# A two-layer gated cross-attention kernel: a second pair of masks for GpSimd, an earlier memset, and two normalisations in one block

## The chip, the cores and the metric

The kernel runs on one core of a Trainium2 chip. The metric is the device time of one execution in microseconds (us); less is better. The core has five engines that work side by side: TensorE (PE, with its weight loads as PEld), VectorE (DVE), ScalarE (ACT), GpSimd (POOL) and SyncE (SP, which issues DMAs). Each engine takes its own instructions strictly in the order in which they stand in its program, and waits on semaphores that others raise.

## What is computed

The reference is two layers of a gated cross-attention model: 16 batches of 56 tokens, 128 channels, 16 heads of 8 channels, and a context of 1500 rows for each batch.

```
x = x + tanh(g_xattn[0]) * xattn0(norm(x), ctx, ctx, bias)
x = x + tanh(g_ffn[0])   * ffn0(norm(x))      # layernorm, self-attention, layernorm, 8 experts
x = x + tanh(g_xattn[1]) * xattn1(norm(x), ctx, ctx, mask)
x = x + tanh(g_ffn[1])   * bitlinear_ffn(norm(x))

norm(x) = (x - mean) / sqrt(var + eps)
xattn:   softmax(q k^T / sqrt(8) + bias) v Wo          # layer 0: a bias for each context row
         scores = where(mask == 0, -1e9, scores)       # layer 1: a 56 x 1500 mask instead
ffn0:    h = norm(y) * s1 + b1, with y = norm(x)       # a norm of a norm
```

## The kernel before

Four stages follow each other, with a barrier of all engines between them: `cross_attention(0)`, `feed_forward`, `cross_attention(1)` and `bitnet`. Inside a stage the work is cut into blocks; a block ends when every engine has come to its end. Nothing schedules the instructions: each engine's program is written out by hand, and only that order and the semaphores decide.

**Cross-attention.** A loop (`batches`) runs over the 16 batches, two in a turn (`body(t, u, nxt, nxt2)`), the last two written out behind it. The 1500 context rows are 12 tiles (`kt`) of 125. For each tile TensorE makes the scores (`scores`, L540), ScalarE takes their exponent from PSUM into a slot of `prob` (`exps`, L674), and TensorE multiplies four tiles at a time with the values (`products`, L563; a "quad" is tiles 0 to 3, 4 to 7, 8 to 11). Scores run `LAG` = 4 tiles ahead of the products, so that in steps 8 to 11 of batch b the scores and exponents of tiles 0 to 3 of the next batch are made. In between TensorE makes the next batch's values (L489) and the keys of the batch after it (`keys`, L483, in steps 5, 6 and 7). ScalarE copies each third of the keys out (`high`, L661), VectorE then makes their low part (`low`, L764), takes the largest key (`bound`, L769 and L772), and later the rows that are subtracted from the scores (`shifts`, L783 to L787). `judge` (L798, L800) decides whether a batch needs an exact maximum; in these data it doesn't. `finish` (L853 to L866) takes a batch's result out of PSUM and divides; after its second instruction it raises `pv_read`, for which TensorE's first quad of the next batch waits, since that overwrites the same bank.

**The mask of layer 1.** There the exponents are multiplied by `keep` (1 or 0) for two tiles at a time, in place: 125 partitions x 1792 numbers, both inputs in SBUF. Of the six pairs of a batch VectorE does five (`mask` at L846: 0/1, 2/3, 4/5, 6/7, 10/11) and GpSimd one (`mask` at L1025: 8/9; `POOLED` holds its tiles). VectorE's order at the end of a batch's turn is: the pair 10/11 of this batch, the pairs 0/1 and 2/3 of the next, `shifts`, `finish`. `products` waits for the masks by the counts `keep_done` (VectorE) and `pooled_done` (GpSimd).

**The start.** SP loads x, then the key bias, then the weights. VectorE waits for the bias and takes its largest and smallest value for each batch (L410, L411) ahead of the first normalisation; GpSimd reduces these over the partitions (L382) and then sets the value buffer `v_sb` to ones (L385, 3456 numbers in each of 125 partitions). ScalarE starts when x is there, loads the table for tanh, then that for the square root. In the next block GpSimd sets rows of `ks` to ones (L1016) before TensorE's first scores.

**Ahead of the self-attention** two blocks `normalise("n1", ...)` and `normalise("n2", ...)` stand one behind the other: the first writes norm(x) into y, the second takes statistics of y and writes norm(y), which TensorE turns and ScalarE scales into `hT`.

Of the kernel before, what the change touches and what calls it, by code (L numbers as in the profile page):

```python
# [41 lines left out]
LAG = 4  # L42
NP = 8
POOLED = (8, 9)
# [30 lines left out]
def program(nc, a, out):  # L75
    ctx = ExitStack()
    with ctx:
# [160 lines left out]


        def cross_attention(L):  # L240
            own = ExitStack()
            with own:
# [103 lines left out]
                else:  # L346
                    def sp_first(sp):
                        sp.dma_start(x[:, :, :], a["x"]).then_inc(x_in, 16)
                        sp.dma_start(key_bias[:, :, :], a["bias"]).then_inc(bias_in, 16)
                        for dst, src in soon:  # L350
                            sp.dma_start(dst, src).then_inc(soon_in, 16)
                        for dst, src in loads[:6]:
                            sp.dma_start(dst, src).then_inc(weights_in, 16)
                        sp.wait_ge(soon_in, 16 * len(soon))
# [12 lines left out]
                    def pool_first(pool):  # L367
# [13 lines left out]
                        pool.wait_ge(halfway, 2)  # L381
                        pool.partition_all_reduce(ext_all[:, :, :].rearrange("p a b -> p (a b)"),  # L382
                                                  ext[:, :, :].rearrange("p a b -> p (a b)"), 128,
                                                  RMAX).then_inc(ext_red, 1)
# [5 lines left out]
                    def dve_first(dve):  # L390
# [3 lines left out]
                        for p in range(2):  # L394
# [12 lines left out]
                        nc.vector.tensor_tensor(pair_sel[:, 1:2], pair_sel[:, 1:2], row17[:, :], ALU.add)  # L407
                        dve.wait_ge(spaces, 1)
# [4 lines left out]
                        dve.wait_ge(x_in, 16)  # L413

                    normalise("n0", x, y)(first={"sp": sp_first, "act": act_first, "pool": pool_first,
                                                 "pe": pe_first, "dve": dve_first})

                with nc.Block() as block:
# [59 lines left out]
                    def _(pe):  # L478
# [66 lines left out]
                        def products(n, p, quad):  # L545
# [214 lines left out]
                    def _(dve):  # L760
# [239 lines left out]
                    def _(pool):  # L1000
# [12 lines left out]
                        if not masked:  # L1013

                            for p in range(2):
# [4 lines left out]
                        def mask(n, p):  # L1020

                            kt = POOLED[0]
# [765 lines left out]
        def feed_forward():  # L1788
            with ExitStack() as own:
# [3 lines left out]
                normalise("n1", x, y)(transposed=False)  # L1793
                normalise("n2", y, h_nat)(affine=(cols["ln1s"], cols["ln1b"]))
# [58 lines left out]
```

## Time and profile before

| | |
|---|---|
| three runs | 899.53 us median (898.13 to 901.15) |
| the profiled execution | 903.75 us, of which 902.0 us is the span from its first to its last instruction |
| mean granted TensorE clock | 0.912 of full speed |
| busy in the span | PE 752.7 us (83%), PEld 583.9 (65%), DVE 592.3 (66%), ACT 536.8 (60%), POOL 120.1 (13%) |

The loop of layer 0 lies at about 40 to 328 us, the feed-forward stage at 336 to 510, the loop of layer 1 at 543 to 849, the last stage behind it. In a row of the timeline the first two numbers are start and length in us; `x3` means that three instructions were merged into the row, and its length is that of the three; in brackets stands how long the engine had been idle before, and who ended that.

### The profile page before, as it was taken

What the parts mean: (1) busy time and instruction counts of PE and PEld (TensorE: products, weight loads), DVE (VectorE), ACT (ScalarE), POOL (GpSimd) and SP (SyncE); (2) the same over time, 40 slices, a digit from 0 to 9 for tenths busy, and PEclk for the clock granted to TensorE, in tenths of its full rate; (3) what the DMA queues carried; (4) which work ended last, traced back from release to release, by engine and by line L of the source; (5) the groups of instructions that cost most, each with busy time, mean ns of one, the idle gap of its engine ahead of it and who ended that gap; (6) DMA issues with size and microseconds to landing.
All of it is one profiled execution on the core that took longest, in us unless ns stands there. A gap on an engine that the chain in (4) does not pass through costs nothing. (4 is left out here: it accounts for less than half of the span.)

```text
span 902.0 us, 26071 instructions
## 1 busy us (share of the span) xinstructions
PE 752.7 (83%) x9891; PEld 583.9 (65%) x9892; DVE 592.3 (66%) x1163; ACT 536.8 (60%) x744; POOL 120.1 (13%) x68
## 2 busy tenths in 40 slices
PE   3788999999999865676999688999999999998624
PEld 1476788778777753355566446777777777777513
DVE  6554455555555334883445586888888888888586
ACT  2775776677667633343322257778877788777122
POOL 5100000000000001910000001111221112211150
PEclk9999999999999996556899889999999999999665
DMA  3787577767875600001011247777567775672000
GB/s 122 158 195 162 137 170 177 195 141 176 190 180 137 137 8 15 1 1 35 19 47 35 75 104 159 170 189 169 137 154 177 187 166 137 162 173 45 1 24 21
DMA packets 34710, 105.66 MB, mean 117 GB/s; under 512 B 11443, under 2 KB 17584, under 8 KB 34664
## 3 DMA queue, kind: packets, MB, share of 16 engines
q1 hardware_dynamic: 29768, 80.46, 40.3%
q10 hardware_dynamic: 4896, 24.58, 8.9%
q8 instruction: 29, 0.48, 0.2%
q14 instruction: 17, 0.14, 0.1%
HBM read 30.59 MB, written 0.46 MB: 34 GB/s over the span
## 5 line engine op out<-in xcount | busy, mean ns | idle before, releaser
L540 PE MATMUL scores_ps<-qs,ks 128*125 128x224 f32 x1536 | 282.0, 310 | 23.0 <-ACT L_prob L674 18.5
L540 PEld LDWEIGHTS scores_ps<-qs,ks 128*125 128x125 f32 x1536 | 201.7, 189 | 88.4 <-issue 43.6
L674 ACT ACTIVATE L_prob<-scores_ps,L_key_bias 125x896 f32<-125x896 f32 x192 | 187.2, 1010 | 79.6 <-PE scores_ps L540 79.6
L674 ACT ACTIVATE L_prob<-scores_ps 125x896 f32<-125x896 f32 x192 | 172.8, 918 | 60.4 <-PE scores_ps L540 60.3
L563 PE MATMUL low_ps<-L_prob,v_sb 125*18 125x112 f32 (+1 forms) x6144 | 169.2, 262 | 15.9 <-DVE L_prob L846 13.3
L846 DVE TENSOR_TENSOR L_prob<-L_prob,keep 125x1792 f32<-125x1792 f32 x80 | 163.2, 2072 | 6.7 <-ACT L_prob L674 5.3
L563 PEld LDWEIGHTS low_ps<-L_prob,v_sb 125*18 125x18 f32 (+1 forms) x6144 | 144.5, 100 | 28.4 <-DVE L_prob L846 16.1
L489 PE MATMUL low_ps<-wvT_sb,ctx_sb 128*125 128x128 f32 x768 | 120.1, 281 | 0.0
L483 PE MATMUL low_ps<-ctx_sb,wkT_sb 128*128 128x500 f32 x192 | 106.2, 645 | 15.5 <-DMA ctx_sb<-ctxT 6.4
L1025 POOL TENSOR_TENSOR L_prob<-L_prob,keep 125x1792 f32<-125x1792 f32 x16 | 64.7, 4042 | 344.4 <-ACT L_prob L674 344.4
L489 PEld LDWEIGHTS low_ps<-wvT_sb,ctx_sb 128*125 128x125 f32 x768 | 98.3, 188 | 11.5 <-issue 11.5
L871 DVE COPY v_sb<-low_ps 125x512 f32<-125x512 f32 x45 | 31.2, 693 | 58.3 <-PE low_ps L489 55.5
L764 DVE SCALAR_TENSOR_TENSOR k_low<-low_ps,k_high 128x500 fp32r<-128x500 f32 x48 | 32.6, 679 | 44.4 <-ACT k_high L663 44.3
L764 DVE SCALAR_TENSOR_TENSOR k_low<-low_ps,bk_sb,k_high 128x500 fp32r<-128x500 f32 x48 | 35.2, 734 | 26.9 <-ACT k_high L661 26.9
L1496 PE MATMUL scores_ps<-hT,moe_w 128*128 128x448 f32 x128 | 52.2, 564 | 0.7 <-PEq L1387 0.7
L769 DVE TENSOR_REDUCE L_kmax<-k_high 128x1 f32<-128x1500 f32 x30 | 51.1, 1705 | 0.0
L483 PEld LDWEIGHTS low_ps<-ctx_sb,wkT_sb 128*128 128x128 f32 x192 | 32.8, 208 | 27.3 <-issue 11.0
L1525 ACT ACTIVATE moe_act_a<-scores_ps 128x448 f32<-128x448 f32 x32 | 17.4, 544 | 51.9 <-PE scores_ps L1496 51.9
L1114 POOL MEMSET sa_future<- 56x56 f32 x1 | 0.1, 143 | 323.5 <-POOLq L171 323.5
L1540 DVE TENSOR_TENSOR moe_hid<-moe_act_a,scores_ps 128x448 f32<-128x448 f32 x32 | 19.9, 621 | 34.2 <-ACT moe_act_a L1525 34.2
L1496 PEld LDWEIGHTS scores_ps<-hT,moe_w 128*128 128x128 f32 x128 | 23.4, 198 | 25.3 <-issue 17.1
L661 ACT ACTIVATE k_high<-low_ps,bk_sb 128x500 fp32r<-128x500 f32 x48 | 32.7, 681 | 9.7 <-PE low_ps L483 9.7
(265 smaller groups left out, 759.2 us busy)
## 6 DMA issues: line engine op xcount, KB each, us to landing
ks<-k_high SPq DMA_DIRECT2D x256, 187.5 KB, 3.9
ctx_sb<-ctxT ACTq DMA_DIRECT2D x32, 750.0 KB, 7.5
ks<-k_low SPq DMA_DIRECT2D x128, 187.5 KB, 7.5
moe_w<-w SPq DMA_DIRECT2D x24, 128.0 KB, 2.2
qs<-L_sh_hi SPq DMA_DIRECT2D x32, 3.5 KB, 5.5
qs<-L_sh_lo SPq DMA_DIRECT2D x32, 3.5 KB, 5.7
x_sb<-x SPq DMA_DIRECT2D x1, 448.0 KB
out<-x_sb SPq DMA_DIRECT2D x1, 448.0 KB
```

The costliest lines, as they stand in the source:

```text
L483: nc.tensor.matmul(banks[c][:, 0:KC], wkT[:, :], ctx_sb[:, p, KC * c:KC * c + KC], start=True, stop=True).then_inc(k_proj, 1)
L489: last = nc.tensor.matmul(banks[c][0:KT, D * j:D * j + D], ctx_sb[:, p, KT * kt:KT * kt + KT], wvT[:, :], start=True, stop=True)
L540: last = nc.tensor.matmul(scores_ps[0:KT, kt % 2, g // 2, GC * (g % 2):GC * (g % 2) + GC], ks[p][:, g, KT * kt:KT * kt + KT], qs[p][:, g, ...
L563: last = nc.tensor.matmul(out_bank[GD * g:GD * g + m, 2 * S * r:2 * S * r + 2 * S], v_flat[:, p, at:at + m], prob[:, slot_of(p, kt), h:h + ...
L661: nc.scalar.activation(dst, src, ACT.Identity, bias=cols["bk1"][:, :]).then_inc(kh_done, 1)
L674: nc.scalar.activation(prob[:, slot_of(p, kt), :, :].rearrange("k (a h) s -> k a (h s)", a=2), scores_ps[0:KT, kt % 2, :, 0:2 * GC], ACT.E ...
L764: nc.vector.scalar_tensor_tensor(k_low[:, p, cc], banks[c][:, 0:KC], cols["bk1"][:, :] if masked else 0.0, k_high[:, p, cc].bitcast(F32), ...
L769: nc.vector.tensor_reduce(kmax[:, :], k_high[:, p, :].bitcast(F32), AX.X, ALU.max, apply_absolute_value=True).then_inc(kmax_done, 1)
L846: nc.vector.tensor_tensor(two, two, keep[:, kt:kt + 2, :].unsqueeze(2) .broadcast_to([KT, 2, H, S]), ALU.mult).then_inc(keep_done, 1)
L871: nc.vector.tensor_copy(v_sb[:, p, VC * c:VC * c + VC, :, 0:TW // 2].rearrange("k t g d -> k (t g) d"), banks[c][0:KT, 0:VC * D].rearrange ...
L1025: nc.gpsimd.tensor_tensor(two, two, keep[:, kt:kt + 2, :].unsqueeze(2) .broadcast_to([KT, 2, H, S]), ALU.mult).then_inc(pooled_done, 1)
L1496: last = nc.tensor.matmul(scores_ps[:, i % 2, k, 0:HALF], w12[:, p, k, 128 * hh:128 * hh + 128], hT[:, HALF * hf:HALF * hf + HALF], start= ...
```

## The change

Three edits, independent of each other.

1. **Masks of layer 1.** GpSimd now does two pairs in each batch, 0/1 and 8/9; VectorE does four. In GpSimd's program the mask 8/9 of batch b stands first and the mask 0/1 of batch b+1 right behind it; the mask 0/1 of batch 0 stands ahead of the loop. `products` waits for other counts.
2. **Start.** GpSimd's memset of `v_sb` now follows its small constants directly. The key bias is loaded behind the three first weights; VectorE's two reductions of it stand behind the first normalisation; GpSimd's reduction over the partitions moves into the next block, ahead of the memsets of `ks`.
3. **Two normalisations.** `normalise_twice` does both in one block. The second takes no statistics of y: its variance is worked out as var * r * r from the first (`r` is the reciprocal root), and its mean is taken as zero.

```
-POOLED = (8, 9)
+POOLED = (0, 8)
+MASKED_BY = {0: (1, 1), 1: (3, 1), 2: (4, 2)}
...
 def products(n, p, quad):
-    pairs = (NKT - len(POOLED)) // 2
-    pe.wait_ge(keep_done, n * pairs + min(QUAD * (quad + 1) // 2, pairs))
-    if QUAD * (quad + 1) > POOLED[0]:
-        pe.wait_ge(pooled_done, n + 1)
+    kept, pooled = MASKED_BY[quad]
+    pe.wait_ge(keep_done, n * 4 + kept)
+    if quad != 1:
+        pe.wait_ge(pooled_done, n * 2 + pooled)
...
 # VectorE, layer 1
-    for kt in range(0, LAG, 2):
-        mask(0, 0, kt)
+    mask(0, 0, 2)
...
-    if masked and kt % 2 and (kt + LAG) % NKT not in POOLED:
+    if masked and kt % 2 and (kt + LAG - 1) % NKT not in POOLED:
...
 # GpSimd
+    pool.partition_all_reduce(ext_all, ext, 128, RMAX).then_inc(ext_red, 1)
+    pool.wait_ge(ext_red, 1)
     for p in range(2):
         pool.memset(ks[p][96:128, :, :].bitcast(F32), 1.0).then_inc(ks_ones, 1)
...
+    if masked:
+        mask(0, 0, POOLED[0])
     def body(t, u, nxt, nxt2):
         if nxt:
             exact(after(t, u, 1)[0])
         if masked:
-            mask(t * 2 + u, u)
+            mask(t * 2 + u, u, POOLED[1])
+        if masked and nxt:
+            mask(after(t, u, 1)[0], 1 - u, POOLED[0])
...
+def normalise_twice(src, once, twice, affine):   # VectorE's part, waits left out
+    for t in range(TT): bn_stats(stats[t], src[t])
+    for t in range(TT): bn_aggr(mv[t], stats[t])
+    ve = var + LN_EPS                             # ScalarE: std = sqrt(ve)
+    r0 = reciprocal(std); newton(r0, r1, r1b, ve)     # four small instructions
+    v2 = r1 * r1; v2 = v2 * var; v2 = v2 + LN_EPS # ScalarE: std2 = sqrt(v2)
+    for t in range(TT): once[t] = (src[t] - mean) * r1[t]
+    q0 = reciprocal(std2); newton(q0, both, q1, v2)
+    for t in range(TT): twice[t] = once[t] * both[t]
...
-normalise("n1", x, y)(transposed=False)
-normalise("n2", y, h_nat)(affine=(cols["ln1s"], cols["ln1b"]))
+normalise_twice(x, y, h_nat, (cols["ln1s"], cols["ln1b"]))
```

VectorE, layer 1, the end of a turn before: the masks 0/1 and 2/3 of the next batch, then the shifts and the first rows of `finish`.

```order
L844 ISA
L846 TENSOR_TENSOR L_prob<-L_prob,keep 125x1792
L844 REGISTER_ALU
L846 TENSOR_TENSOR L_prob<-L_prob,keep 125x1792
L783 TENSOR_SCALAR L_sh_hi<-low_ps 16x56
L785 TENSOR_REDUCE L_cmax<-low_ps 16x1
L786 ISA
L787 SCALAR_TENSOR_TENSOR L_sh_lo<-low_ps,L_sh_hi 16x56
L790 REGISTER_ALU
L853 TENSOR_SCALAR L_o_other<-low_ps,pair_sel 128x112
L855 ISA
L856 SCALAR_TENSOR_TENSOR L_o_sum<-low_ps,pair_sel,L_o_other 128x112
```

The same place now; the one mask left is that of tiles 2/3.

```order
L914 ISA
L916 TENSOR_TENSOR L_prob<-L_prob,keep 125x1792
L853 TENSOR_SCALAR L_sh_hi<-low_ps 16x56
L855 TENSOR_REDUCE L_cmax<-low_ps 16x1
L856 ISA
L857 SCALAR_TENSOR_TENSOR L_sh_lo<-low_ps,L_sh_hi 16x56
L860 REGISTER_ALU
L923 TENSOR_SCALAR L_o_other<-low_ps,pair_sel 128x112
L925 ISA
L926 SCALAR_TENSOR_TENSOR L_o_sum<-low_ps,pair_sel,L_o_other 128x112
```

One mask left VectorE's queue ahead of the shifts and `finish`; these still stand behind the mask of 2/3.

GpSimd, layer 1, the end of a turn before: one mask, then the next batch's look at the flag.

```order
L1023 ISA
L1025 ISA
L1025 TENSOR_TENSOR L_prob<-L_prob,keep 125x1792
L1002 REGISTER_ALU
L1004 TENSOR_LOAD L_flag
```

And now, the masks of 8/9 and of the next batch's 0/1.

```order
L1095 ISA
L1097 ISA
L1097 TENSOR_TENSOR L_prob<-L_prob,keep 125x1792
L1095 ISA
L1097 TENSOR_TENSOR L_prob<-L_prob,keep 125x1792
L1071 REGISTER_ALU
L1073 TENSOR_LOAD L_flag
```

The second mask follows the first with nothing between them but register work.

GpSimd at the start, before: constants, the reduction over partitions (L382), the memset of `v_sb`, the end of the block, the memsets of `ks`.

```order
L379 AFFINE_SELECT headsel<-headsel 128x16
L382 ISA
L382 ISA L_ext_all<-L_ext 128x32
L385 MEMSET v_sb 125x3456
L171 UNCONDITIONAL_BRANCH
L999 UNCONDITIONAL_BRANCH
L1016 MEMSET ks 32x6000 x2
```

And now.

```order
L451 AFFINE_SELECT headsel<-headsel 128x16
L453 MEMSET v_sb 125x3456
L172 UNCONDITIONAL_BRANCH
L1068 UNCONDITIONAL_BRANCH
L1083 ISA
L1083 ISA L_ext_all<-L_ext 128x32
L1089 MEMSET ks 32x6000 x2
```

The memset no longer stands behind the reduction, which moved across the block's end.

## Rows read from the trace of the kernel before

**Rows 1.** Windows: stretch, us, busy PE, PEld, DVE, ACT, POOL; PE clock, DMA share, GB/s.
```profile
600.00:700.00 100.00, 93.15 (x1467) 76.04 (x1466) 88.47 (x110) 78.82 (x116) 20.47 (x6) 1.00 0.73 168
```

**Rows 2.** TensorE's groups by line, 563 to 840 us: what its products wait for.
```profile
L563 PE MATMUL low_ps<-L_prob,v_sb 125*18 125x112 f32 (+1 forms) x2880 | 79.2, 262 | 10.1 <-DVE L_prob L846 9.5 <-issue 0.6
```

**Rows 3.** Timeline of one batch's turn in layer 1 (one of 14 alike).
```profile
729.50 0.74 DVE L764 SCALAR_TENSOR_TENSOR k_low<-low_ps,bk_sb,k_high 128x500 fp32r<-128x500 f32 x1 [0.63 <-ACT k_high L661]
...
731.00 3.49 ACT L674 ACTIVATE L_prob<-scores_ps 125x896 f32<-125x896 f32 x4 [0.73 <-PE scores_ps L540]
...
732.18 5.89 DVE L846 TENSOR_TENSOR L_prob<-L_prob,keep 125x1792 f32<-125x1792 f32 x3
...
734.25 1.73 PE L563 MATMUL low_ps<-L_prob,v_sb 125*18 125x112 f32 x64 [0.71 <-DVE L_prob L846]
...
737.98 0.20 DVE L783 TENSOR_SCALAR L_sh_hi<-low_ps 16x56 fp32r<-16x56 f32 x1
...
739.43 0.01 DVE L860 LOAD_MASK_SELECT L_o_tot<-L_o_sum  x1 [0.15 <-DVE L_o_sum L856]
...
739.95 0.30 PE L563 MATMUL low_ps<-L_prob,v_sb 125*32 125x112 f32 x4
```

**Rows 4.** The masks by tile: ns min/median/max, first and last start, forms.
```profile
L846 DVE TENSOR_TENSOR L_prob<-L_prob,keep x80: 2003/2018/4464, 543.1 to 838.7; 125x1792 f32<-125x1792 f32 x80
L1025 POOL TENSOR_TENSOR L_prob<-L_prob,keep x16: 3997/4032/4243, 557.0 to 837.0; 125x1792 f32<-125x1792 f32 x16
```

**Rows 5.** Timeline, the last two batches: masks of both engines at the same time.
```profile
820.26 4.00 POOL L1025 TENSOR_TENSOR L_prob<-L_prob,keep 125x1792 f32<-125x1792 f32 x1 [14.11 <-ACT L_prob L674]
...
822.18 3.96 DVE L846 TENSOR_TENSOR L_prob<-L_prob,keep 125x1792 f32<-125x1792 f32 x1 [2.07 <-ACT L_prob L674]
...
833.45 3.95 DVE L846 TENSOR_TENSOR L_prob<-L_prob,keep 125x1792 f32<-125x1792 f32 x2
...
837.01 4.24 POOL L1025 TENSOR_TENSOR L_prob<-L_prob,keep 125x1792 f32<-125x1792 f32 x1 [12.75 <-ACT L_prob L674]
...
838.67 4.46 DVE L846 TENSOR_TENSOR L_prob<-L_prob,keep 125x1792 f32<-125x1792 f32 x1 [1.27 <-ACT L_prob L674]
```

**Rows 6.** Timeline, self-attention: a GpSimd instruction and a VectorE multiplication that meet.
```profile
364.35 5.31 POOL L1139 TENSOR_SCALAR mask_f<-mask_i 56x1500 f32<-56x1500 int32 x1
...
368.03 1.35 DVE L1331 TENSOR_TENSOR sa_p<-sa_p,sa_row_inv 128x896 f32<-128x896 f32 x1
...
380.81 1.10 DVE L1331 TENSOR_TENSOR sa_p<-sa_p,sa_row_inv 128x896 f32<-128x896 f32 x1
```

**Rows 7.** Layer 1's first batch: TensorE waits for a load (timeline).
```profile
554.31 1.11 PE L483 MATMUL low_ps<-ctx_sb,wkT_sb 128*128 128x500 f32 x2 [2.70 <-DMA ctx_sb<-ctxT]
```

**Rows 8.** Windows (columns as in rows 1), one microsecond soon after that wait.
```profile
556.00:557.00 1.00, 1.00 (x3) 0.40 (x2) 0.74 (x1) 1.00 (x3) 0.00 (x0) 0.50 0.00 0
```

**Rows 9.** Timeline of the start.
```profile
7.28 1.28 ACT L216 ACT_TABLE_LOAD   x1
...
9.17 3.06 POOL L385 MEMSET v_sb<- 125x3456 f32 x1
...
9.45 2.80 DVE L201 TENSOR_SCALAR n0r<-n0r 128x7 f32<-128x7 f32 x1
...
15.70 10.13 POOL L1016 MEMSET ks<- 32x6000 f32 x2 [3.47 <-POOLq L171]
...
36.99 1.42 PE L540 MATMUL scores_ps<-qs,ks 128*125 128x224 f32 x8
```

**Rows 10.** Timeline of the two normalisations ahead of the self-attention.
```profile
339.46 0.17 DVE L197 TENSOR_TENSOR n1r<-n1r 128x7 f32<-128x7 f32 x1
...
340.27 1.88 DVE L206 TENSOR_SCALAR y_sb<-x_sb,n1mv,n1r 128x128 f32<-128x128 f32 x7
...
344.88 0.20 DVE L194 RECIPROCAL n2r<-n2std 128x7 f32<-128x7 f32 x1 [0.27 <-ACT n2std L216]
...
345.92 1.89 DVE L206 TENSOR_SCALAR oP<-y_sb,n2mv,n2r 128x128 f32<-128x128 f32 x7
```

More of the change, by code:

```diff
@@ L237, in normalise, with _, then, newton @@
             return phase
+        def normalise_twice(src, once, twice, affine):
+            with ExitStack() as own:
+                stats = sb("nt_stats", [128, TT, 6], F32, own)
+                mv = sb("nt_mv", [128, TT, 2], F32, own)
+                std, ve, r0, r1, r1b, v2, q0, q1 = (sb("nt_" + n, [128, TT], F32, own)
+                                                   for n in ("std", "ve", "r0", "r1", "r1b", "v2", "q0", "q1"))
+                std2, both = (sb("nt_" + n, [128, TT], F32, own) for n in ("std2", "both"))
+                dv, root, normed, turned, small = (sem("nt_" + n, own)
+                                                   for n in ("dv", "root", "normed", "turned", "small"))
+                with nc.Block() as block:
+                    @block.vector
+                    def _(dve):
+                        steps = 0
+                        def then(last):
+                            nonlocal steps
+                            steps += 1
+                            last.then_inc(small, 1)
+                            dve.wait_ge(small, steps)
+                        def newton(r, out, tmp, var):
+                            then(nc.vector.tensor_tensor(tmp[:, :], r[:, :], r[:, :], ALU.mult))
+                            then(nc.vector.tensor_tensor(tmp[:, :], tmp[:, :], var[:, :], ALU.mult))
+                            then(nc.vector.tensor_scalar(tmp[:, :], tmp[:, :], -0.5, 1.5, ALU.mult, ALU.add))
+                            then(nc.vector.tensor_tensor(out[:, :], tmp[:, :], r[:, :], ALU.mult))
+                        for t in range(TT):
+                            nc.vector.bn_stats(stats[:, t, :], src[:, t, :]).then_inc(dv, 1)
+                        for t in range(TT):
+                            dve.wait_ge(dv, t + 1)
+                            nc.vector.bn_aggr(mv[:, t, :], stats[:, t, :]).then_inc(dv, 1)
+                        dve.wait_ge(dv, 2 * TT)
+                        nc.vector.tensor_scalar(ve[:, :], mv[:, :, 1], LN_EPS, None, ALU.add).then_inc(dv, 1)
+                        dve.wait_ge(root, 1)
+                        then(nc.vector.reciprocal(r0[:, :], std[:, :]))
+                        newton(r0, r1, r1b, ve)
+                        then(nc.vector.tensor_tensor(v2[:, :], r1[:, :], r1[:, :], ALU.mult))
+                        then(nc.vector.tensor_tensor(v2[:, :], v2[:, :], mv[:, :, 1], ALU.mult))
+                        nc.vector.tensor_scalar(v2[:, :], v2[:, :], LN_EPS, None, ALU.add).then_inc(dv, 1)
+                        for t in range(TT):
+                            nc.vector.tensor_scalar(once[:, t, :], src[:, t, :], mv[:, t, 0:1], r1[:, t:t + 1],
+                                                    ALU.subtract, ALU.mult).then_inc(dv, 1)
+                        dve.wait_ge(root, 2)
+                        then(nc.vector.reciprocal(q0[:, :], std2[:, :]))
+                        newton(q0, both, q1, v2)
+                        for t in range(TT):
+                            dve.wait_ge(dv, 2 * TT + 3 + t)
+                            nc.vector.tensor_scalar(twice[:, t, :], once[:, t, :], both[:, t:t + 1], None,
+                                                    ALU.mult).then_inc(normed, 1)
+                    @block.scalar
+                    def _(act):
+                        act.wait_ge(dv, 2 * TT + 1)
+                        nc.scalar.activation(std[:, :], ve[:, :], ACT.Sqrt).then_inc(root, 1)
+                        act.wait_ge(dv, 2 * TT + 2)
+                        nc.scalar.activation(std2[:, :], v2[:, :], ACT.Sqrt).then_inc(root, 1)
+                        for c, (lo, hi) in enumerate(((0, 4), (4, TT))):
+                            act.wait_ge(turned, hi)
+                            nc.scalar.activation(hT[:, 128 * lo:128 * hi], proj_ps[:, c, 0:128 * (hi - lo)],
+                                                 ACT.Identity, scale=affine[0][:, :], bias=affine[1][:, :])
+                    @block.tensor
+                    def _(pe):
+                        for t in range(TT):
+                            pe.wait_ge(normed, t + 1)
+                            nc.tensor.transpose(proj_ps[:, t // 4, 128 * (t % 4):128 * (t % 4) + 128],
+                                                twice[:, t, :], ident[:, :]).then_inc(turned, 1)
@@ L407, in dve_first, with dve_last @@
                         nc.vector.tensor_tensor(pair_sel[:, 1:2], pair_sel[:, 1:2], row17[:, :], ALU.add)
+                        dve.wait_ge(x_in, 16)
+                    def dve_last(dve):
                         dve.wait_ge(spaces, 1)
@@ L1018, in _, with mask @@
                         exact(0)
-                        def mask(n, p):
-                            kt = POOLED[0]
+                        def mask(n, p, kt):
                             pool.wait_ge(exp_done, n * NKT + (kt + 2))
```

12 lines of the change are left out of this document (5 added, 7 removed).

## The prediction

> **What bounds the kernel now.** I read the windows first, then TensorE's groups in the loop of layer 1, then one turn of that loop on the timeline, and last the places where GpSimd and VectorE work at the same time. In the windows the loop shows TensorE at 93% and VectorE at 88% of the time, at full granted clock [rows 1]: TensorE sets the pace and VectorE is not far behind. What TensorE still waits for there is 10.1 us over the loop ahead of its products, 9.5 of it for VectorE's masks [rows 2]. So a reader may expect that taking a 2.02 us mask [rows 4] from VectorE in each batch gives back some of these 10 us. The timeline has to tell which mask it is that TensorE waits for, and where the new GpSimd mask falls.
>
> **How a turn hangs together** [rows 3]. The wait, 0.71 us at 734.25, is ahead of a batch's last quad and is for the pair 10/11. That mask is the first of the three that start at 732.18 and ends at 732.18 + 2.02 = 734.20. It starts when it does because VectorE's order puts it behind the largest key, that behind the third `low` at 729.50, and there VectorE itself had stood idle for 0.63 us for ScalarE's copy of the keys, which TensorE makes. The masks 0/1 and 2/3 of the next batch come only after it. Taking 0/1 off VectorE therefore leaves this wait as it is.
>
> **The third edit first: two normalisations in one block.** The first one's output starts at 340.27, the second one's at 345.92, so the second costs 5.65 us [rows 10]. In the new block these stand between the same two points: three small instructions for the variance; they go at the pace of the four Newton steps, (340.27 - 339.46) / 4 = 0.20 each, so 0.61. Then the seven scalings, 1.88, during which ScalarE takes its second root. Then the reciprocal and four Newton steps, 345.92 - 344.88 = 1.04. Sum 3.53, gain **2.1 us**. Behind it everything is unchanged and starts that much earlier. The bounds are 1.8 (should the second reciprocal wait for the root) and 2.4.
>
> **The second edit: the start** [rows 9]. A VectorE instruction on 7 numbers (L201) takes 2.80 us there; its like takes 0.17 [rows 10]. It starts at 9.45, while GpSimd's memset of the value buffer runs from 9.17 to 12.23, and ends at 12.25: it was held for the memset's length. Put behind the constants, the memset is over long before. Gain 2.80 - 0.17 = **2.63 us**. The two reductions of the bias that leave VectorE's way gain nothing more: the square root needs ScalarE's table, which is loaded only at 7.28 + 1.28 = 8.56, and by then VectorE's statistics are ready in either order. What the edit moves in its place: GpSimd's reduction over the partitions now runs ahead of the memsets of `ks`. Those end at 15.70 + 10.13 = 25.83 and TensorE needs them at 36.99, so a few microseconds more are hidden by 11 us. Were that cover gone, each microsecond of the reduction would count. Bounds 2.3 to 3.3.
>
> **The first edit: GpSimd's second mask.** Its own price is seen: 4.03 us, and GpSimd has the time, being busy for 20% of the loop [rows 1, 4]. What decides is what else then runs. The trace has two places where both engines have such a mask [rows 5]. VectorE's mask at 822.18 takes 3.96 in place of 2.02; GpSimd's had started at 820.26 and ended at 824.26, and VectorE's ended 1.88 later. VectorE's at 838.67 takes 4.46; GpSimd's ended at 841.25 and VectorE's again 1.88 after that. And GpSimd's, asked for at 837.01 while VectorE's second mask ran until 833.45 + 3.95 = 837.40, ended 3.85 after that moment. So the two don't run side by side: whichever starts second stands still until the first is through.
>
> Now the order in a turn [rows 3]. The exponents of tiles 0 to 3 are the four from 731.00, 0.87 apart, so 0/1 is ready for GpSimd at 732.74. VectorE's mask 10/11 has been running since 732.18, so GpSimd gets in at 734.20 and is through at 734.20 + 3.85 = 738.05. VectorE's next mask, 2/3, is ready at 734.49, just behind GpSimd's start. It is held, and ends at 738.05 + 1.88 = 739.93. Before, with both masks on VectorE, it ended at 732.18 + 5.89 = 738.07. VectorE has one mask less and is **1.86 us later**.
>
> Queued behind this mask on VectorE are the shifts (737.98) and `finish`. The latter raises `pv_read` just before 739.43, and TensorE's first quad of the next batch, at 739.95, waits for that. Moved by 1.86 us, `pv_read` comes at about 741.29, and TensorE stands for 741.3 - 739.95 = **1.35 us**. Nothing takes this up later in the turn: the next keys, ScalarE's copies and with them the next mask 10/11 all follow from TensorE's order behind this quad, so they slide by the same 1.35. VectorE's remaining 0.5 us of delay goes into its idle time ahead of the keys (0.63). The next turn then looks the same, and pays again.
>
> How often: for the first quads of batches 1 to 14, 14 x 1.35 = 18.9 us. In the last batch there is no later work to hide behind; there the mask 2/3, and later 10/11, each stand behind a GpSimd mask, and the tail ends later by one such delay, about 1.9. The first batch costs nothing: TensorE waits 2.70 us for a load that was issued earlier [rows 7], and this covers it; without that cover it would cost one more delay. Together **+20.8 us**. The bounds of one turn: if GpSimd's run counts with its usual 4.03 in place of 3.85, 1.55; if `pv_read` comes 0.3 us earlier in `finish` than I read it, 1.05. That is 15 to 24 us with the tail. Below it lies only another order of the two engines (rivals).
>
> A row speaks against the whole hold: in the self-attention a VectorE multiplication of two SBUF inputs took 1.35 at 368.03, where its like takes 1.10, though a GpSimd instruction ran from 364.35 to 369.66 [rows 6]. VectorE got in before GpSimd's end there. The Trainium skill (SBUF — State Buffer, section "Who interferes with whom") says that a VectorE instruction with two SBUF inputs and a GpSimd instruction that reads SBUF exclude each other for the whole of the one that began. By it the multiplication would have stood until 369.66; row 368.03 doesn't agree, the two rows of masks do. By the rule the sum stands as it is; by row 368.03 the hold would be 0.25 and the sum would be that of the first rival. I take the masks' rows, which are the same instruction pair with the same shapes.
>
> **The sum.** Against the profiled execution: 903.75 - 2.1 - 2.6 + 20.8 = 919.9 us. That execution is 4.22 us above the median of the three runs; I take the difference, +16.1, onto the median: 899.53 + 16.1 = **915.6 us**.
>
> **The rivals.**
> - *The mask leaves VectorE and holds nobody* (faster). For it: GpSimd is idle, and row 368.03. Against it: both meetings of these two masks. Then the loop keeps its pace, since the 0.71 stays: 899.53 - 4.7 = 894.8. Should the waits of [rows 2] go too, down to 885. It decides whether VectorE's mask of 2/3 takes 2 or 5 us.
> - *VectorE goes first* (no change). GpSimd's mask, waiting since 732.74, might not get in at 734.20, and VectorE's 2/3 would run from 734.49 to 736.5. GpSimd's would then end at 736.5 + 3.85 = 740.35, 0.4 us after TensorE wanted it at 739.95: 14 x 0.45 = 6.3, with the tail some 7, so 899.53 - 4.7 + 7 = 902. For it: the gap is 0.3 us. Against it: at 837.40 GpSimd took over at once.
> - *The longer gap costs clock* (slower still). After TensorE's wait of 2.70 us the granted clock is 0.50, the lower of its two levels, 1.2 GHz, for some microseconds [rows 7, 8]. If the new gap of 1.35 did so for 3 us of each turn, 14 x 1.5 = 21 more: 937. Against it: the clock stays at 1.00 with gaps of 0.71 in each turn [rows 1, 3].
> - *The change doesn't do what it says*: for the mask that is the first forecast, where VectorE gives up work and yet ends later.
>
> **How the numbers follow.** My forecast 0.77, nobody held 0.10, VectorE first 0.08, clock 0.05. A measurement can tell about 0.3% here, which is 896.8 to 902.2. Faster is the first rival, 0.10. Within 0.3% is most of the second and a little of a forecast whose hold is short, 0.08. Slower is the rest, 0.82. The forecast's own range is 910 to 921. The range that should hold 8 times in 10 reaches further to both sides, over the second rival at 902 and part of the way to the clock's 937, 901 to 924; left out are the first rival below and most of the clock above.
>
> **What would show it.** In the profile of the changed kernel: L201's counterpart at 0.17 and TensorE's first keys about 2.6 us earlier; 3.5 us between the two sets of seven scalings; GpSimd's 0/1 masks at 5 to 5.5 us, standing first and then running; VectorE's 2/3 masks at some 5 us; TensorE's first quads idle by about 1.3 us, released by VectorE's `finish`; turns longer by as much. The prediction is wrong if VectorE's 2/3 masks take 2 us, if GpSimd gets in only behind them, or if the clock in the loop falls below 1.00.

## The result and the profile after

The changed kernel takes 927.85 us (median of 4 runs, 924.41 to 931.84), the kernel before 900.34 us beside it: ratio 1.0301, 95% interval 1.0267 to 1.0334. The prediction was 915.6 with a range of 901 to 924. The direction is right, the size is not: the time is 12 us above the forecast. Ratios and intervals, here and below, are taken from the fast runs alone and medians from all runs, so a ratio need not be that of the two medians beside it. The profiled execution took 929.56 us with a span of 927.7. Cut at points that both kernels have (VectorE's `finish` of a batch, the first statistics of a normalisation), the two traces compare so:

| stretch (us) | before | after | difference | predicted |
|---|---|---|---|---|
| start to the first `finish` of layer 0 | 62.33 | 63.83 | +1.50 | -2.6 |
| to the normalisations' statistics | 274.50 | 274.17 | -0.33 | 0 |
| to the statistics ahead of the experts | 80.69 | 79.11 | -1.58 | -2.1 |
| to the first `finish` of layer 1 | 151.96 | 153.55 | +1.59 | 0 |
| to the last `finish` of layer 1 | 276.97 | 299.62 | +22.65 | +20.8 |
| to the end | 55.55 | 57.42 | +1.87 | 0 |
| span | 902.0 | 927.7 | +25.7 | +16.1 |

Two rows carry most of the miss. The loop lost 1.9 us more than predicted, and at the start a gain of 2.6 became a loss of 1.5. The +1.87 at the end stands where the change does nothing; in the ten profiled executions of the experiments below this stretch took 54.1 to 57.4 us, so it needs no cause in the change. Of the +1.59, 0.7 lie ahead of layer 1's first masks (in the experts and in the start of the stage) and 0.9 in layer 1's first batch, for which I had counted no delay; whether that is the masks' or chance stays open (in the ten this stretch took 148.3 to 151.6, the most in the run with the masks' edit alone). The +1.50 at the start is one execution against one, too: the experiments below show that the gain is gone, not that 1.5 us are lost.

**The loop.** The window that answers to [rows 1] (same columns), TensorE's group that answers to [rows 2], and the masks by tile as in [rows 4]:

```profile
600.00:700.00 100.00, 86.29 (x1364) 70.11 (x1363) 88.90 (x100) 72.83 (x108) 45.15 (x10) 1.00 0.66 154
```

```profile
L633 PE MATMUL low_ps<-L_prob,v_sb 125*18 125x112 f32 (+1 forms) x2816 | 78.1, 263 | 33.2 <-DVEq L929 21.1 <-DVE L_prob L916 10.1 <-issue 2.0
```

```profile
L1097 POOL TENSOR_TENSOR L_prob<-L_prob,keep x32: 3998/4048/5387, 543.4 to 859.7; 125x1792 f32<-125x1792 f32 x32
```

The clock stays at 1.00. VectorE has lost 16 of 80 masks and is busy for 88.9% of the time, as before. TensorE's old wait for VectorE's masks is still there (10.1 us), and 21.1 us stand beside it for L929, the signal `pv_read` in `finish`. One turn, to be read beside [rows 3]:

```profile
705.23 2.02 DVE L916 TENSOR_TENSOR L_prob<-L_prob,keep 125x1792 f32<-125x1792 f32 x1
...
705.86 5.27 POOL L1097 TENSOR_TENSOR L_prob<-L_prob,keep 125x1792 f32<-125x1792 f32 x1 [1.51 <-ACT L_prob L744]
...
707.38 1.73 PE L633 MATMUL low_ps<-L_prob,v_sb 125*18 125x112 f32 x64 [0.79 <-DVE L_prob L916]
707.57 5.43 DVE L916 TENSOR_TENSOR L_prob<-L_prob,keep 125x1792 f32<-125x1792 f32 x1 [0.33 <-ACT L_prob L744]
...
714.38 0.01 DVE L930 LOAD_MASK_SELECT L_o_tot<-L_o_sum  x1 [0.15 <-DVE L_o_sum L926]
...
714.62 1.63 PE L633 MATMUL low_ps<-L_prob,v_sb 125*32 125x112 f32 x58 [1.48 <-DVEq L929]
```

GpSimd asks for 0/1 at 705.86, stands until VectorE's 10/11 ends at 707.25, and ends at 711.13, 3.88 later. VectorE's 2/3 starts at 707.57, stands, and ends at 713.00, 1.87 after GpSimd. The shuffle behind `pv_read` is at 714.38, and TensorE, which had stood for 1.48, goes on at 714.62. Turns (from one `finish` to the next) are 20.33 us, 18.71 before.

**The start**, to be read beside [rows 9]:

```profile
2.11 2.98 POOL L453 MEMSET v_sb<- 125x3456 f32 x1
18.30 0.45 POOL L1083 PARTITION_ALL_REDUCE L_ext_all<-L_ext  x1 [13.22 <-issue]
18.82 10.13 POOL L1089 MEMSET ks<- 32x6000 f32 x2
```

```profile
8.96 0.17 DVE L202 TENSOR_SCALAR n0r<-n0r 128x7 f32<-128x7 f32 x1
...
24.84 0.15 DVE L997 TENSOR_TENSOR L_halflim<-L_ext_all 1x16 f32<-1x16 f32 x1
24.93 0.14 DVE L1001 TENSOR_REDUCE L_kmax<-L_kmax_parts 128x1 f32<-128x3 f32 x1
25.10 3.90 DVE L1003 TENSOR_SCALAR L_bound_in<-L_q_abs,L_kmax 128x56 f32<-128x56 f32 x1
25.26 3.75 DVE L1009 TENSOR_SCALAR L_halflim<-L_halflim 1x16 f32<-1x16 f32 x1
```

```profile
12.62 4.89 PE L553 MATMUL low_ps<-ctx_sb,wkT_sb 128*128 128x500 f32 x6 [0.83 <-PEq L172]
...
29.14 0.26 PE L568 MATMUL low_ps<-L_bound_in,headsel 128*16 128x56 f32 x2 [2.38 <-DVE L_bound_in L1003]
```

The first part came as predicted, and a little better: the held instruction is at 0.17, and TensorE's first keys start at 12.62 in place of 15.74. Then it is lost. GpSimd's second block begins at about 12.6, but its reduction starts only at 18.30, and the memsets of `ks` run to 18.82 + 10.13 = 28.95. VectorE's instruction for the bound starts at 25.10 and ends at 29.00, with the memset. In the kernel before it took 0.25:

```profile
8.84 0.45 POOL L382 PARTITION_ALL_REDUCE L_ext_all<-L_ext  x1 [6.66 <-issue]
...
28.18 0.25 DVE L933 TENSOR_SCALAR L_bound_in<-L_q_abs,L_kmax 128x56 f32<-128x56 f32 x1
...
29.68 0.27 PE L498 MATMUL low_ps<-L_bound_in,headsel 128*16 128x56 f32 x2
```

TensorE works on that operand at 29.14, before at 29.68: of 3.12 us, 0.54 are left.

**The normalisations**, to be read beside [rows 10]:

```profile
338.00 1.45 DVE L268 BATCH_NORM_STATS2 nt_stats<-x_sb 128x6 f32<-128x128 f32 x7 [1.13 <-PEq L98]
...
341.92 1.88 DVE L283 TENSOR_SCALAR y_sb<-x_sb,nt_mv,nt_r 128x128 f32<-128x128 f32 x7
...
344.75 1.46 DVE L290 TENSOR_SCALAR oP<-y_sb,nt_both 128x128 f32<-128x128 f32 x7
```

From the statistics to the start of the second output it takes 344.75 - 338.00 = 6.75 us, before 345.92 - 336.83 = 9.09 (its first statistics start at 336.83): 2.34 gained, and 0.43 more because the last scalings multiply by one number each (1.46 for the seven, 1.89 before).

### The profile page after: what moved, and what is told of

It reads as the page before. It is cut to its first block and busy times, and to the rows that moved or that the text cites. A ratio compares the mean times of both kernels' runs of the same rounds, so it can differ in the third digit from the quotient of the medians.

```text
span 927.7 us, 26060 instructions
## 1 busy us (share of the span) xinstructions
PE 757.5 (82%) x9891; PEld 587.9 (63%) x9892; DVE 613.7 (66%) x1135; ACT 536.1 (58%) x744; POOL 201.8 (22%) x84
## 5 line engine op out<-in xcount | busy, mean ns | idle before, releaser
L1097 POOL TENSOR_TENSOR L_prob<-L_prob,keep 125x1792 f32<-125x1792 f32 x32 | 146.4, 4574 | 287.0 <-ACT L_prob L744 287.0
L633 PE MATMUL low_ps<-L_prob,v_sb 125*18 125x112 f32 (+1 forms) x6144 | 171.2, 264 | 40.3 <-DVEq L929 21.1
L916 DVE TENSOR_TENSOR L_prob<-L_prob,keep 125x1792 f32<-125x1792 f32 x64 | 184.9, 2890 | 15.3 <-ACT L_prob L744 13.4
L1573 PEld LDWEIGHTS scores_ps<-hT,moe_w 128*128 128x128 f32 x128 | 23.6, 200 | 25.6 <-issue 17.4
```

Source lines behind the costliest of these rows:

```text
L633: last = nc.tensor.matmul(out_bank[GD * g:GD * g + m, 2 * S * r:2 * S * r + 2 * S], v_flat[:, p, at:at + m], prob[:, slot_of(p, kt), h:h + ...
L916: nc.vector.tensor_tensor(two, two, keep[:, kt:kt + 2, :].unsqueeze(2) .broadcast_to([KT, 2, H, S]), ALU.mult).then_inc(keep_done, 1)
L1097: nc.gpsimd.tensor_tensor(two, two, keep[:, kt:kt + 2, :].unsqueeze(2) .broadcast_to([KT, 2, H, S]), ALU.mult).then_inc(pooled_done, 1)
L1573: last = nc.tensor.matmul(scores_ps[:, i % 2, k, 0:HALF], w12[:, p, k, 128 * hh:128 * hh + 128], hT[:, HALF * hf:HALF * hf + HALF], start= ...
```

## The experiments

My theory now: (1) the masks cost what the loop lost, by the exclusion of the two engines; (2) the start gives its gain back because the reduction comes late, the memsets behind it hold VectorE, and TensorE waits; (3) the normalisations give some 2.4. The rivals: the whole loss is the masks' and the start keeps its gain; or the edits hinder one another.

**The second and third edit without the masks** (the masks' edit undone).

> The second and third edit without the masks. My theory now: the gain at the start is lost, because the reduction over the partitions begins only about 5.7 us into the second block, the memset of the keys' ones behind it runs to about 29, and VectorE's 0.25 us instruction for the bound (7 us earlier than that ready) stands until its end; TensorE then waits and its clock falls. So by 60 us nothing of the 3.1 us is left (0 to 1.5 us later than before), the normalisations give 2.3: 898 to 900, ratio 0.997 to 1.000. By the prediction's steps (start -2.6, normalisations -2.1) it would be 895.6, ratio 0.995. If the masks' edit were not the whole rest of the loss, this kernel would be slower than before.

Measured: 902.32 us against 903.70, ratio 0.9995 (0.9964 to 1.0026). Together the two edits bring nothing that can be measured, where the prediction's steps gave -4.7. The reduction starts at 18.54, VectorE's instruction for the bound stands from 25.55 for 3.68, TensorE's bound is at 29.38, and the first `finish` at 63.73, 1.4 later than in the trace before. The turns of layer 1 are back at 18.71, but for the first two.

```profile
25.55 3.68 DVE L1002 TENSOR_SCALAR L_bound_in<-L_q_abs,L_kmax 128x56 f32<-128x56 f32 x1
25.72 3.53 DVE L1008 TENSOR_SCALAR L_halflim<-L_halflim 1x16 f32<-1x16 f32 x1
...
29.38 0.26 PE L567 MATMUL low_ps<-L_bound_in,headsel 128*16 128x56 f32 x2 [2.09 <-DVE L_bound_in L1002]
```

**The first edit alone** (the other two undone).

> The first edit alone. By the two traces the loop of layer 1 is longer by 1.62 us in each of 13 turns and by some 2.5 in the first and the last ones: +23.6, so 924, ratio 1.026. By the prediction's sum +20.8, 921, ratio 1.023. If the edits hindered one another (the masks pay only because the loop begins in another place), less than +20.

Measured: 929.47 us, ratio 1.0303 (1.0261 to 1.0344). The masks alone cost all of the loss; there is no hindrance between the edits. The trace has the same turns of 20.33 (one of 21.94). The 23.6 us that I summed from the loop are at the interval's lower end, and too high for the trace they came from: 12 turns there are 1.62 longer, not 13, the first 1.50 and the last two 1.39 and 0.37, together the 22.65 of the table (23.3 in this run). The middle of the interval would be 27; the rest isn't in the loop, and the profiled execution had lost 5.3 us by the end of layer 0, in code that is the same as before. 3.0 of these lie at the start: the first `finish` is at 65.35, before at 62.33. So a difference of 1.5 there, between two executions, says nothing.

**The third edit alone.**

> The third edit alone. Prediction: -2.1 (bounds 1.8 to 2.4), ratio 0.9977. From the two traces, first transposes of the self-attention: -2.6 from the statistics on, ratio 0.9971. Rival: some of it is lost at the Wo projection and the experts, whose clock and loads set their own pace, then -1 or less, ratio 0.999.

Measured: 903.57 us, ratio 0.9986 (0.9954 to 1.0017): by the time it can't be told from nothing. The trace shows it: from the statistics to those ahead of the experts 78.2 us (417.37 - 339.16) in place of 80.7.

**The reduction kept in the first block.** The two reductions of the bias stand in VectorE's wait for the root, GpSimd's reduction behind the value buffer's memset:

```
 pool.memset(v_sb[:, :, :, :, :], 1.0)
+pool.wait_ge(halfway, 2)
+pool.partition_all_reduce(ext_all, ext, 128, RMAX).then_inc(ext_red, 1)
...
 if not masked:
-    pool.partition_all_reduce(ext_all, ext, 128, RMAX).then_inc(ext_red, 1)
-    pool.wait_ge(ext_red, 1)
     for p in range(2):
         pool.memset(ks[p][96:128, :, :].bitcast(F32), 1.0).then_inc(ks_ones, 1)
```

> As start_norm, but the two reductions of the bias stand between VectorE's statistics and the root, and GpSimd's reduction over the partitions follows the value buffer's memset in the first block, so that the memsets of the keys' ones open the second block: they should run from 12.6 to 22.8, ahead of VectorE's instruction for the bound at 25.1, which then takes 0.25. My theory: the 3.1 us stay through layer 0, with the normalisations 895, ratio 0.994. Rival one: the early gain is lost anyway (the transfers of the next keys or the clock at 30 to 40 us set the time), then as start_norm, 898 to 900. Rival two: the reduction over the partitions needs its 5.7 us of lead wherever it stands, then the first block ends 1 to 3 us later and the gain is smaller by that, 896 to 898.

Measured: 900.85 us, ratio 0.9965 (0.9931 to 0.9999). The second rival is right about the place, and more so than it says:

```profile
2.11 2.98 POOL L454 MEMSET v_sb<- 125x3456 f32 x1
13.88 0.45 POOL L456 PARTITION_ALL_REDUCE L_ext_all<-L_ext  x1 [8.79 <-issue]
14.63 5.09 POOL L1091 MEMSET ks<- 32x6000 f32 x1 [0.31 <-POOLq L171]
```

VectorE's reductions were through at 7.46 and the memset at 5.09, yet GpSimd's reduction starts at 13.88. So the first block ends later, and the first keys come at 14.67, not at 12.62. But the memsets now end at 14.63 + 10.13 = 24.76, VectorE's bound takes 0.25 at 27.05, and the first `finish` comes at 59.96, 2.4 earlier than before (61.33 in pair_turned below, which has the same start).

**The held instructions in another form.** As start_norm; only VectorE's two small instructions are written with two inputs from memory (`half_range` is a small tile of constants that VectorE fills at the start):

```
-nc.vector.tensor_scalar(bound_in[:, :], q_abs[:, 0:S], kmax[:, :], None, ALU.mult)
+nc.vector.tensor_tensor(bound_in[:, :], q_abs[:, 0:S], kmax[:, 0:1].broadcast_to([128, S]), ALU.mult)
...
-nc.vector.tensor_scalar(halflim[:, :], halflim[:, :], -0.5, RANGE / 2, ALU.mult, ALU.add)
+nc.vector.scalar_tensor_tensor(halflim[:, :], halflim[:, :], -0.5, half_range[:, :], ALU.mult, ALU.add)
```

> start_norm with the same place and order, only VectorE's two small instructions that stood until the end of the keys' memset are written with two inputs from memory instead of one (a multiplication by the spread largest key, and the bias' limit with a constant tile). My theory (the form of the instruction decides): they take 0.25 and 0.16 at about 25.3, TensorE's bound follows at about 26.7 in place of 29.4, the next keys at 30 in place of 32.5, and the first finish of layer 0 comes at 60 to 61 (63.7 in start_norm, 62.3 before). Rival (anything on VectorE stands until a memset on GpSimd ends, or the keys' largest value comes late): no change, bound at 29.4.

Measured (one run, 890.41 us):

```profile
23.79 5.09 POOL L1091 MEMSET ks<- 32x6000 f32 x1
...
24.95 0.22 DVE L1004 TENSOR_TENSOR L_bound_in<-L_q_abs,L_kmax 128x56 f32<-128x56 f32 x1
25.08 0.16 DVE L1010 SCALAR_TENSOR_TENSOR L_halflim<-L_halflim,L_half_range 1x16 f32<-1x16 f32 x1
...
26.22 0.27 PE L569 MATMUL low_ps<-L_bound_in,headsel 128*16 128x56 f32 x2
```

Under the same memset, in the same place, the two instructions take 0.22 and 0.16 in place of 3.68 and 3.53. TensorE's bound comes 3.16 earlier (26.22 against 29.38), the first `finish` 5.9 earlier (57.83 against 63.73). This is the step that decides the start. The Trainium skill (SBUF — State Buffer, section "Who interferes with whom") says that a `tensor_scalar` of VectorE can enter a mode that excludes any GpSimd instruction, and that a two-input one meets only a GpSimd instruction that reads the memory. These rows agree on both: the memset reads nothing.

The 2.7 us beyond the 3.16 come with a different clock. The windows (columns as in [rows 1]) from 38 to 44 us of the changed kernel, of start_norm, of bound_form, of memset_first (the next experiment, in which nothing is held but the bound comes at 29.72) and of the kernel before, in this order:

```profile
38.00:44.00 6.00, 3.87 (x21) 3.63 (x20) 2.55 (x3) 5.50 (x6) 0.00 (x0) 0.73 0.77 172
```

```profile
38.00:44.00 6.00, 3.77 (x22) 3.41 (x21) 2.55 (x3) 5.34 (x6) 0.00 (x0) 0.78 0.71 160
```

```profile
38.00:44.00 6.00, 5.68 (x64) 5.17 (x68) 2.12 (x8) 5.40 (x7) 0.00 (x0) 1.00 1.03 225
```

```profile
38.00:44.00 6.00, 3.78 (x20) 3.16 (x19) 2.67 (x4) 5.04 (x6) 0.00 (x0) 0.78 0.64 147
```

```profile
38.00:44.00 6.00, 3.67 (x31) 3.30 (x31) 2.55 (x3) 5.65 (x7) 0.00 (x0) 1.00 0.81 181
```

With the hold, part of this stretch ran at the lower of TensorE's two levels (granted 0.73 and 0.78); in bound_form the clock is full. But it isn't the hold by itself: in memset_first the clock is 0.78 as well, and so it is in masks_only, which has the start of the kernel before and no hold, while the kernel before shows 1.00. What lowers the clock there stays open. It can be why the changed kernel, 0.54 earlier at the bound, is 1.50 later at the first `finish`: its clock is 0.55 from 32 to 38 us and 0.73 in the next 6, in the kernel before 0.72 and 1.00.

**The memsets first, the reduction behind them**, in the second block.

```
-pool.partition_all_reduce(ext_all, ext, 128, RMAX).then_inc(ext_red, 1)
-pool.wait_ge(ext_red, 1)
 for p in range(2):
     pool.memset(ks[p][96:128, :, :].bitcast(F32), 1.0).then_inc(ks_ones, 1)
 pool.wait_ge(ks_ones, 2)
+pool.partition_all_reduce(ext_all, ext, 128, RMAX).then_inc(ext_red, 1)
+pool.wait_ge(ext_red, 1)
```

> start_norm with the two memsets of the keys' ones ahead of the reduction over the partitions in the second block, so they run from about 12.7 to 22.8 and hold nothing that VectorE has there. The question is the 5.7 us that the reduction lets pass between the block's start and its own. If they begin only where GpSimd comes to the reduction, it runs at 28.5, VectorE's correction of the bias (ready at 24.6) waits for it, TensorE's bound comes at about 30.5 and nothing is gained. If they pass beside other work of GpSimd, it runs at 22.9, nobody waits, and the bound comes at 26.3 as in bound_form, the first finish at 58 to 60.

```profile
12.59 10.13 POOL L1085 MEMSET ks<- 32x6000 f32 x2 [7.49 <-POOLq L171]
28.30 0.45 POOL L1087 PARTITION_ALL_REDUCE L_ext_all<-L_ext  x1 [5.58 <-issue]
```

The first alternative holds: 5.58 us of nothing between the memset's end and the reduction, though its input had been ready since 11.8. VectorE's correction of the bias waits for it until 28.79, TensorE's bound is at 29.72 (900.07 us, one run). So this lead is GpSimd's own and is paid where the reduction stands. In the kernel before it was not to be seen: GpSimd stands idle for 6.66 us ahead of its reduction at 8.84 there, and VectorE's reductions, for which it waits, end at 6.48, within these 6.66. The Trainium skill (GPSIMD Engine Reference, section "2.1 Instruction dispatch") tells of a load of code of about 6 us ahead of the first call of a loaded routine, which no instruction of the profile shows; the 5.58 us and the changed kernel's 5.7 agree with that, though no run here shows that it is this load.

**Nobody masks 0/1.** The changed kernel without GpSimd's second mask.

```
-pool: mask(0, 0, POOLED[0]) ahead of the loop
-pool: if masked and nxt: mask(after(t, u, 1)[0], 1 - u, POOLED[0])
-pe:   if quad != 1: pe.wait_ge(pooled_done, n * 2 + pooled)
+pe:   if quad == 2: pe.wait_ge(pooled_done, n + 1)
```

> The changed kernel without GpSimd's mask of 0/1; nobody masks this pair (left out of the computation), so VectorE has one mask less and GpSimd no second one. My theory: only the meeting of the two engines costs the 1.62 us of a turn, and VectorE's freed 2 us are worth nothing, since TensorE waits for the mask 10/11: turns of 18.7 us as before, VectorE's 2/3 at 2.02, the wait ahead of the last quad still 0.7. Rival: VectorE's time is worth something, turns of 18.0 or less. Rival: the longer turn comes from the order of VectorE's masks or the waits, not from GpSimd: turns of 20.3.

```profile
702.02 1.73 PE L633 MATMUL low_ps<-L_prob,v_sb 125*18 125x112 f32 x64 [0.71 <-DVE L_prob L916]
702.30 2.03 DVE L916 TENSOR_TENSOR L_prob<-L_prob,keep 125x1792 f32<-125x1792 f32 x1 [0.33 <-ACT L_prob L744]
```

Turns are 18.71 us. VectorE's 2/3 takes 2.03 and the wait for 10/11 is 0.71 as before. So the mask that was taken from VectorE is worth nothing here even when it vanishes altogether: the change had nothing to win in the loop. (The one run took 911.28; its layer 0, the same code as in start_norm, took 6 us longer from first to last `finish`.)

**A memset in the place of the mask.** GpSimd multiplies 8 elements and clears unused memory instead of masking 0/1:

```
+if kt == POOLED[0]:
+    nc.gpsimd.tensor_tensor(beside[:, 0:8], keep[:, kt, 0:8], keep[:, kt, 8:16], ALU.mult)
+    pool.memset(beside[:, 8:], 0.0).then_inc(pooled_done, 1)
+    return
```

> The changed kernel with GpSimd's mask of 0/1 replaced by a multiplication of 8 elements and a memset of 125 x 1560 of unused memory, some 1.4 us (0/1 stays unmasked). The first start of the loop had a memset of GpSimd under which VectorE's instructions with two inputs ran on, and only those with one input stood. If that is how the two engines exclude each other, VectorE's mask 2/3 takes 2.02 during the memset and turns are 18.7. If any work of GpSimd holds VectorE's masks, 2/3 takes some 3.2 and ends 1.2 later; the turn then is 18.7 to 19.

```profile
711.08 2.02 DVE L917 TENSOR_TENSOR L_prob<-L_prob,keep 125x1792 f32<-125x1792 f32 x1
711.71 1.46 POOL L1099 TENSOR_TENSOR L_beside<-keep 125x8 f32<-125x8 f32 x1 [1.52 <-ACT L_prob L745]
713.10 1.40 POOL L1100 MEMSET L_beside<- 125x1560 f32 x1
...
713.43 2.02 DVE L917 TENSOR_TENSOR L_prob<-L_prob,keep 125x1792 f32<-125x1792 f32 x1 [0.33 <-ACT L_prob L745]
```

VectorE's 2/3 takes its 2.02, with GpSimd's memset under its first 1.07. The multiplication of 8 elements, which reads, took 1.46: it stood until VectorE's 10/11 was through at 713.10. Turns are 18.78. By these rows it is the reading of GpSimd's mask that excludes VectorE's, and the size of an instruction doesn't matter for being held. (900.84 us, one run.)

**The pair turned.** early_red with the masks' edit, but GpSimd takes 2/3 and VectorE 0/1:

```
-POOLED = (0, 8)
+POOLED = (2, 8)
...
-mask(0, 0, 2)
+mask(0, 0, 0)
```

> early_red with the masks' edit, but the pair turned: GpSimd takes 2/3 and VectorE keeps 0/1, which is ready when VectorE comes out of 10/11. My theory: VectorE goes first (0.3 us before 2/3 is ready), GpSimd's 2/3 stands for VectorE's 0/1 and then runs 3.85, ending about 5.85 after the end of 10/11; TensorE wants the first quad 5.75 after it. So turns of 18.7 to 18.9, total like early_red or up to 3 us above: ratio 0.996 to 1.000. Rival: GpSimd's end is later still or holds VectorE's finish (its product of two inputs), turns of 19.5 or more, ratio over 1.010. Rival: VectorE's time pays, turns under 18.5, ratio under 0.993.

```profile
715.18 3.96 DVE L922 TENSOR_TENSOR L_prob<-L_prob,keep 125x1792 f32<-125x1792 f32 x2
717.33 1.73 PE L639 MATMUL low_ps<-L_prob,v_sb 125*18 125x112 f32 x64 [0.79 <-DVE L_prob L922]
717.57 5.44 POOL L1099 TENSOR_TENSOR L_prob<-L_prob,keep 125x1792 f32<-125x1792 f32 x1 [3.26 <-ACT L_prob L750]
...
723.06 1.74 PE L639 MATMUL low_ps<-L_prob,v_sb 125*32 125x112 f32 x64
```

VectorE goes first. Its two masks take 3.96, GpSimd's ends at 723.01, 3.87 after them, and TensorE's quad starts at 723.06 without a listed wait. Turns are 18.83: with the same two engines and the same number of masks on each, 1.5 of the 1.62 us a turn are gone. Total 904.26 us, ratio 1.0026 (0.9994 to 1.0059). That is a little over what I expected from early_red, 0.9965; in the profiled executions the difference is not in the loop (277.7 us from first to last `finish`, 280.2 in early_red) but in layer 0, the same code in both (272.0 against 264.3). Nothing shows a gain by the masks.

**The best version, timed.** bound_form again (no masks' edit).

> bound_form again, timed: the start and the normalisations without the masks, with VectorE's two small instructions in a form that the memset doesn't hold. By the traces: first finish of layer 0 4.5 us earlier than before, normalisations 2.4: 6.9 us under before, ratio 0.992 (0.989 to 0.996). Were the single run of 890 chance, ratio as start_norm, 0.997 to 1.003.

Measured: 898.49 us against 904.42, ratio 0.9947 (0.9915 to 0.9979), 0.5% faster than the kernel before, by more than the interval. The single 890.41 was partly chance. In the trace the first `finish` is at 58.53, 3.8 earlier than before, and the 2.4 of the normalisations come on top.

## Why the prediction was wrong, point by point

- **The step that failed: the cover of the moved reduction.** The prediction let GpSimd's reduction pass ahead of the memsets of `ks`, "hidden by 11 us", since TensorE needs these at 36.99. Two things were wrong. The reduction moved the memsets not by its 0.45 us: with its lead it cost 6 us of GpSimd's time. And TensorE's scores were not the first to need the memset's end: VectorE's instruction for the bound needs it too, though it doesn't read what is cleared, as L201 hadn't read what held it. The prediction had this very mechanism in hand for L201, and didn't ask which VectorE instruction would come to lie under the next memset; nor did it look at the form, for the row that it took as L201's like (339.46) is an instruction with two inputs. A step from -2.6 to +1.5 is 4.1 us; bound_form shows that with this hold gone the first `finish` lies 4.5 us before that of the kernel before (3.8 in two_inputs). Of the 4.1 only the lost gain is firm: the three traces with the old start have the first `finish` at 62.33, 62.88 and 65.35, the four with the new one and its hold at 61.78, 63.73, 63.83 and 63.98.
- **The masks: the mechanism was right, the size too small.** GpSimd's 0/1 in at the end of 10/11, 2/3 held, `pv_read` late, nothing taken up later in the turn: all in the rows. From the end of 10/11 to that of 2/3 I had 5.73 and it is 5.75. The turn pays 1.62 in place of 1.35. Of the difference, 0.24 is the time from the shuffle behind `pv_read` (714.38) to TensorE's start (714.62): I had let TensorE start with the signal. The other 0.04 come from `pv_read`, 7.13 after 10/11's end where I had 7.09. My upper bound for a turn, 1.55, left the signal out too. The loop from first to last `finish` became 22.65 longer (predicted with its tail 20.8), and that these lie so near is partly luck: the 14 turns for which I had 18.9 pay 22.3, but the last one, for which I had 1.9, only 0.37. (The 15 us at the lower end of my bounds also left this tail out; with it they are 16.6.)
- **The wait for 10/11** stays, as said (0.79; 0.71 before). The 0.08 come in every run in which GpSimd has a second piece of work in the turn (masks_only, lock_memset and pair_turned have 0.79 too, no_01 has 0.71); why stays open, as in pair_turned GpSimd asks only after TensorE has started.
- **The normalisations** were right in their sum, 2.34 from the statistics on, predicted 2.1 with bounds 1.8 to 2.4, but not in its parts. The three small instructions stand ahead of the first output, not between the two: the first output comes 0.48 later behind its statistics (3.92 us, before 3.44), and between the two sets of scalings lie 2.83 us, not 3.53.
- **The first part of the start** was right in mechanism: 0.17 in place of 2.80. The keys came 3.12 earlier, not 2.63, because `x` arrived sooner and with it ScalarE's first table load, which waits for it (at 5.20, before at 5.68). That VectorE's statistics start at 4.80 in place of 6.40 gains nothing, as forecast: VectorE then waits 1.39 us for the root. My "nothing more" was 0.5 short.
- **The sum.** Of the 9.6 us between +16.1 and +25.7, the start is 4.1, the loop 1.9, the normalisations' stretch 0.5, and 3.1 in the three stretches for which I had counted nothing, most of it within what executions differ by. The other 2.6 of the 12.2 us are 1.8 by which the medians lie further apart than the two profiled executions, and 0.8 by which the kernel before ran slower beside this one than in the three runs that I started from. The start and the loop alone would have made the forecast 921.6, still inside the range: what carried the result beyond 924 is the rest, for which no run shows one cause. The range ended at 924 because I gave the clock in the loop 0.05 as the only way to be slower still, and no chance at all to the start's cover.
- **Row 368.03**, which spoke against the whole hold [rows 6], weighed less than the masks' own rows, and rightly: it shows a hold as well. In the changed kernel the same two instructions meet so:

```profile
363.05 5.30 POOL L1216 TENSOR_SCALAR mask_f<-mask_i 56x1500 f32<-56x1500 int32 x1
...
365.87 2.21 DVE L1408 TENSOR_TENSOR sa_p<-sa_p,sa_row_inv 128x896 f32<-128x896 f32 x1
```

VectorE starts earlier under GpSimd's instruction than in row 368.03 and takes 2.21 in place of 1.35. In eleven of the twelve traces it takes 1.35 to 2.62, the longer the earlier it starts, and ends 0.27 ahead of GpSimd's end. In lock_memset it starts 1.24 ahead of that end and takes 1.09, as alone. So it does stand, and is let in more than 1 us before GpSimd's instruction ends; why so early stays open, as VectorE's masks end 1.87 behind GpSimd's, close to their full 2.02.
- **The rivals**: nobody held, VectorE first and the clock are refuted by the turn above. "VectorE first" is what happens with the pair turned.

## What to carry to other kernels

Before work moves between VectorE and GpSimd, list for every GpSimd instruction what VectorE runs under it, by form: a VectorE instruction with two inputs from SBUF stands behind a GpSimd instruction that reads, a scaling with one input from SBUF even behind a memset, and GpSimd stands behind VectorE's masks in the same way. (Not every one-input instruction does: under the memsets of `ks` a scaling out of PSUM took 0.61 and a copy of 128x96 took 0.24, the copy as much as where no memset runs.) A moved instruction's cover is the first one who needs anything behind it, held engines included, not the one who needs its result. And a helper takes over work at a gain only where the wait that ends last is for that work: leaving the mask out altogether brought nothing, and which pair the helper took decided between 0.1 and 1.6 us a turn.

## What the runs showed that I had not expected

- GpSimd's reduction over the partitions lets 5.58 us pass after its predecessor when its input is long there; behind the value buffer's memset at the start it was 8.79, 6.4 of them after its input was there, and why it is more there stays open.
- A VectorE instruction on 16 numbers stood 3.75 us under a memset of GpSimd, and written with two inputs it took 0.16 in the same place.
- Executions differ in code that is the same: layer 0 from first to last `finish` took 264.0 to 272.0 us over these kernels, its start with the old code 62.3 to 65.4, a turn of layer 1 nearly always 18.71. With 12 runs the interval is still 0.3%, so a gain of 2 us, such as that of the normalisations, is told by the stretch in the trace and not by the total.
